# Graph attention over sorted edges: the next batch's maxima and left factors are worked out inside the current batch's messages, message weights are kept in PSUM, slot numbers are staged a batch ahead

**Trace summary.** How to read it: one execution, slowest core, us unless ns; L and a number is a source line. 1 busy time by engine, 2 the same in 40 slices (tenths; PEclk the granted TensorE clock), 3 DMA queues, 4 the chain that set the end, 5 groups by cost and what they waited for, 6 DMA issues and landing times. The chain is left out here.

```text
span 4349.3 us, 68500 instructions
## 1 busy us (share of the span) xinstructions
PE 2554.7 (59%) x15059; PEld 2018.6 (46%) x15059; DVE 3092.3 (71%) x8003; ACT 1980.1 (46%) x6009; POOL 2099.0 (48%) x2038
## 2 busy tenths in 40 slices
PE   0011157453666666666666666666666437999996
PEld 0011124232444444444444444444444337999996
DVE  7998987746666666666666666666666756888885
ACT  3000012252554555445554455554545445777774
POOL 0000000005777777777777777777777271222221
PEclk9975578676777777777777777777777558999998
DMA  2000000004444444444444444444444236777775
GB/s 74 0 0 0 0 29 28 15 0 135 130 131 131 129 129 127 134 128 129 127 127 132 128 129 128 128 132 129 127 129 128 76 139 191 211 209 217 210 210 163
DMA packets 257521, 502.29 MB, mean 115 GB/s; under 512 B 57260, under 2 KB 163574, under 8 KB 256704
## 3 DMA queue, kind: packets, MB, share of 16 engines
q0 software_dynamic: 107616, 268.44, 23.0%
q1 hardware_dynamic: 140896, 222.28, 16.0%
q10 hardware_dynamic: 8960, 11.04, 0.8%
HBM read 452.74 MB, written 54.33 MB: 117 GB/s over the span
## 5 line engine op out<-in xcount | busy, mean ns | idle before, releaser
L1054 POOL DMA_INDIRECT rows<-table,indices x1808 | 1808.4, 1000 | 1557.9 <-DMA indices<-columns 1008.4
L1250 PE MATMUL ps_sum<-rows,keys 128*128 128x265 f32 x3616 | 1122.5, 462 | 248.8 <-ACT rows L1082 243.7
L1250 PEld LDWEIGHTS ps_sum<-rows,keys 128*128 128x128 f32 x3616 | 781.4, 228 | 486.9 <-ACT rows L1082 213.2
L1082 ACT ACTIVATE rows<-rows 128x64 f32<-128x64 f32 x3616 | 908.1, 338 | 0.0
L1117 DVE TENSOR_TENSOR_SCAN ps_hr<-lane_breaks,ps_hr 16x512 f32<-16x512 f32 x113 | 137.5, 1217 | 473.2 <-PE ps_hr L1226 468.2
L1178 DVE SCALAR_TENSOR_TENSOR acc<-acc,scale,part 128x65 f32 x1808 | 399.5, 283 | 66.5 <-DVE part L1171 17.8
L1675 POOL DMA_INDIRECT sums<-acc,token_i x112 | 179.4, 1601 | 552.0 <-DVE acc L1750 525.3
L1238 PE MATMUL ps_turned<-identb,in_row_t 128*128 128x128 bf16 x1808 | 232.3, 269 | 290.1 <-DVE rows L1140 209.2
L1078 ACT ACTIVATE keys<-ps_turned 128x512 f32<-128x512 bf16 x452 | 265.4, 587 | 264.0 <-PE ps_turned L1238 263.3
L1171 DVE TENSOR_TENSOR part<-ps_sum,scale 128x260 f32<-128x260 f32 x452 | 193.8, 429 | 240.0 <-issue 238.7
L1238 PEld LDWEIGHTS ps_turned<-identb,in_row_t 128*128 128x128 bf16 x1808 | 154.7, 118 | 408.4 <-DVE rows L1140 169.5
(11 more groups left out here) (346 smaller groups left out, 3951.9 us busy)
## 6 DMA issues: line engine op xcount, KB each, us to landing
acc<-in_L_ffn_W_dram SPq DMA_DIRECT2D x112, 1024.0 KB, 5.5
ranks<-ranks_kept SPq DMA_DIRECT2D x113, 512.0 KB
rows<-table,indices POOLq DMA_INDIRECT x1808
acc<-in_slots SPq DMA_DIRECT2D x56, 258.0 KB
table<-acc ACTq DMA_DIRECT2D x49, 130.0 KB, 1.9
X<-in_x_dram SPq DMA_DIRECT2D x6, 1024.0 KB
breaks_kept<-breaks SPq DMA_DIRECT2D x4, 1024.0 KB, 7.1
lane_breaks<-breaks_kept SPq DMA_DIRECT2D x113, 32.0 KB
```

The lines of the kernel that those rows point to most:

```text
L1054: pool.indirect_dma_start(rows[:, u, t, 0:TW], None, table, bass.IndirectOffsetOnAxis(indices[:, u, t:t + 1], 0)).then_inc(S[f"gathered{u} ...
L1082: act.activation(heads[:, t, h, 0:HD], heads[:, t, h, 0:HD], ACT.Copy, scale=heads[:, t, h, HD:HP]).then_inc(S["last_messages_made"], 1)
L1250: ins = pe.matmul(ps_sum[:, g, 0:TW + HEADS + 1], in_row[:, g * GT + k, :], rows[:, u, g * GT + k, 0:TW + HEADS + 1], start=(k == 0), stop ...
```

**Old kernel.**

| | us |
|---|---|
| time, median of 3 runs (4347.1 to 4348.9) | 4347.49 |
| the profiled execution, its own time | 4351.1 |
| its span in the profile | 4349.3 |
| POOL busy over the span | 2099.0 (48%) |
| DVE busy over the span | 3092.3 (71%) |
| POOL L1054, the indirect DMAs, x1808 | 1808.4 |
| DVE L1185, its half of the messages, x452 | 310.1 |

**Reference program.**

```python
h = (x @ W).reshape(n, NHEAD, OUT_FEATS)
h_l = (a_l * h).sum(-1)
h_r = (a_r * h).sum(-1)
e = h_l[row] + h_r[col]
e = jnp.where(e > 0, e, ALPHA * e)          # ALPHA = 0.2
m = jax.ops.segment_max(e, row, num_segments=n)
ex = jnp.exp(e - m[row])
denom = jax.ops.segment_sum(ex, row, num_segments=n)
att = ex / (denom[row] + 1e-16)
msg = att[:, :, None] * h[col]
out = jax.ops.segment_sum(msg, row, num_segments=n)
```

**Patch.** TensorE turns the next batch's `h_r`, turns its maxima and spreads its `h_l` in groups 2 and 3 of the current batch; VectorE runs the two scans of the next batch in group 2, and adds the sums of the batch before behind each message instead of ahead of it. ScalarE copies the next batch's `h_r` at the end of group 1. The weights that VectorE's messages are multiplied by are copied from SBUF into free columns of the `ps_sum` banks, and L1185 reads them there. SyncE stages the slot numbers of batch n + 1 ahead of its other transfers of batch n.

```diff
--- before.py
+++ after.py
@@ -999,11 +999,12 @@
             ps_turned = pb(s2, "ps_turned", [P, G], BF16)
             so_far = ps_hr[0:LANES, :]
             ps_sum = pb(s2, "ps_sum", [P, GP, 512])
+            weights = ps_sum[:, :, 320:320 + VT * HEADS].rearrange("p g (k h) -> p g k h", k=VT)
             ps_left = ps_left_bank[:, 0:BT * 3 * HEADS].rearrange("p (t q h) -> p t q h", t=BT, h=HEADS)
             ps_top = ps_top_bank[:].rearrange("p (k l) -> p k l", k=GT)[:, :, 0:LANES].rearrange("p k (h g) -> p k h g", h=HEADS)
             names = ([f"indices_staged{u}" for u in range(RING)] + [f"gathered{u}" for u in range(RING)] + [f"breaks_in{u}" for u in range(RING)] +
                      ["ranks_in", "in_row_t_made", "left_copied", "hr_copied", "hr_turned", "so_far_made", "in_group_made", "left_spread", "top_turned", "slot_chain2",
-                      "below_made", "extras_made", "exp_made", "acc_cleared", "in_row_turned", "in_row_kept", "messages_made", "last_messages_made", "summed", "row_chain", "delta_made",
+                      "below_made", "extras_made", "exp_made", "weights_kept", "acc_cleared", "in_row_turned", "in_row_kept", "messages_made", "last_messages_made", "summed", "row_chain", "delta_made",
                       "scale_made", "carried", "part_made", "acc_added", "ready"])
             S = {n: sem(n) for n in names}
             block = s2.enter_context(nc.Block())
@@ -1025,16 +1026,25 @@
             def exists(n):
                 return not isinstance(n, int) or 0 <= n < NP
 
+            def following(i, u):
+                return (i, u + 1) if u + 1 < RING else (i + 1, 0)
+
             def heads_of(u):
                 return rows[:, u, :, 0:TW].rearrange("p t (h c) -> p t h c", h=HEADS)
 
             @block.sync
             def _(sp):
+                def stage(i, u):
+                    wait(sp, f"gathered{u}", i * 16 * BT)
+                    sp.sem_inc(waits_passed, 1)
+                    sp.dma_start(indices[:, u, :], columns[:, bass.ds(i * RING + u, 1), :].rearrange("p a k -> p (a k)")).then_inc(S[f"indices_staged{u}"], 16)
+
+                stage(0, 0)
+
                 def step(i, u):
                     n = i * RING + u
-                    wait(sp, f"gathered{u}", i * 16 * BT)
-                    sp.sem_inc(waits_passed, 1)
-                    sp.dma_start(indices[:, u, :], columns[:, bass.ds(n, 1), :].rearrange("p a k -> p (a k)")).then_inc(S[f"indices_staged{u}"], 16)
+                    if exists(n + 1):
+                        stage(*following(i, u))
                     wait(sp, "in_group_made", n - RING + 1)
                     sp.sem_inc(waits_passed, 1)
                     sp.dma_start(breaks[:, u, 0:G], breaks_kept[bass.ds(n, 1), :, :].rearrange("a h (g t) -> (a h g) t", g=GP)).then_inc(S[f"breaks_in{u}"], 16)
@@ -1061,14 +1071,16 @@
                     wait(act, "acc_added", n * GP * HEADS)
                     act.activation(scale[:], delta[:], ACT.Exp).then_inc(S["scale_made"], 1)
 
+                def keep_hr(i, u):
+                    wait(act, f"gathered{u}", (i + 1) * 16 * BT)
+                    wait(act, "hr_turned", i * RING + u)
+                    act.activation(hr_kept[:].rearrange("p k h g -> p g k h"), heads_of(u)[:, :, :, HD].rearrange("p (g k) h -> p g k h", g=GP), ACT.Copy).then_inc(S["hr_copied"], 1)
+
+                keep_hr(0, 0)
+
                 def step(i, u):
                     n = i * RING + u
                     heads = heads_of(u)
-                    wait(act, f"gathered{u}", (i + 1) * 16 * BT)
-                    wait(act, "hr_turned", n)
-                    act.activation(hr_kept[:].rearrange("p k h g -> p g k h"), heads[:, :, :, HD].rearrange("p (g k) h -> p g k h", g=GP), ACT.Copy).then_inc(S["hr_copied"], 1)
-                    if exists(n - 1):
-                        scales(n - 1)
                     wait(act, "below_made", n + 1)
                     act.activation(heads[:, :, :, HD], below[:], ACT.Exp).then_inc(S["exp_made"], 1)
                     wait(act, "exp_made", n + 1)
@@ -1076,11 +1088,15 @@
                         wait(act, "in_row_turned", n * GP + g + 1)
                         wait(act, "summed", (n - 1) * GP + g + 1)
                         act.activation(in_row[:, g * GT:(g + 1) * GT, :].rearrange("p k r -> p (k r)"), ps_turned[:], ACT.Copy).then_inc(S["in_row_kept"], 1)
+                        if g == 0 and exists(n - 1):
+                            scales(n - 1)
                         for k in range(VT, GT):
                             t = g * GT + k
                             for h in range(HEADS):
                                 act.activation(heads[:, t, h, 0:HD], heads[:, t, h, 0:HD], ACT.Copy,
                                                scale=heads[:, t, h, HD:HP]).then_inc(S["last_messages_made"], 1)
+                        if g == 1 and exists(n + 1):
+                            keep_hr(*following(i, u))
                 turns(act, step)
                 scales(NP - 1)
 
@@ -1177,32 +1193,40 @@
                         a = acc[:, bass.ds(b, 1), h * HP:(h + 1) * HP].rearrange("p a c -> p (a c)")
                         dve.scalar_tensor_tensor(a, a, scale[:, 0, h, g:g + 1], part[:, g % 2, h, :], ALU.mult, ALU.add).then_inc(S["acc_added"], 1)
 
+                def keep_weights(n, u):
+                    wait(dve, "exp_made", n + 1)
+                    dve.tensor_copy(weights, heads_of(u)[:, :, :, HD].rearrange("p (g k) h -> p g k h", g=GP)[:, :, 0:VT, :]).then_inc(S["weights_kept"], 1)
+
                 def messages(n, u, g):
                     heads = heads_of(u)
                     if g == 0:
-                        wait(dve, "exp_made", n + 1)
+                        wait(dve, "weights_kept", n + 1)
                     t = g * GT
                     dve.tensor_tensor(heads[:, t:t + VT, :, 0:HD], heads[:, t:t + VT, :, 0:HD],
-                                      heads[:, t:t + VT, :, HD:HP].broadcast_to([P, VT, HEADS, HD]), ALU.mult).then_inc(S["messages_made"], 1)
+                                      weights[:, g].unsqueeze(3).broadcast_to([P, VT, HEADS, HD]), ALU.mult).then_inc(S["messages_made"], 1)
 
                 def step(i, u):
                     n = i * RING + u
-                    group_maxima(i, n, u)
+                    slot_steps(n, u)
                     if exists(n - 1):
                         row_steps(n - 1)
-                    slot_steps(n, u)
+                    keep_weights(n, u)
                     for g in range(GP):
+                        messages(n, u, g)
                         if exists(n - 1):
                             add_sums(n - 1, g)
-                        messages(n, u, g)
                         if exists(n + 1):
                             copy_left(n + 1, g)
+                            if g == 2:
+                                j, w = following(i, u)
+                                group_maxima(j, n + 1, w)
                     if exists(n + 1):
                         row_masks(n + 1)
                 for g in range(GP):
                     copy_left(0, g)
                 row_masks(0)
                 dve.memset(acc[:], 0.0).then_inc(S["acc_cleared"], 1)
+                group_maxima(0, 0, 0)
                 turns(dve, step)
                 row_steps(NP - 1)
                 for g in range(GP):
@@ -1212,36 +1236,51 @@
 
             @block.tensor
             def _(pe):
-                def step(i, u):
-                    n = i * RING + u
+                def spread_left(n):
                     wait(pe, "in_row_t_made", n + 1)
                     wait(pe, "left_copied", (n + 1) * GP)
                     wait(pe, "below_made", n)
                     for t in range(BT):
                         ins = pe.matmul(ps_left[:, t].rearrange("p q h -> p (q h)"), in_row_t[:, t * P:(t + 1) * P], left[:, t // GT, :], start=True, stop=True)
                     ins.then_inc(S["left_spread"], 1)
+
+                def turn_hr(n):
                     wait(pe, "hr_copied", n + 1)
                     wait(pe, "in_group_made", n)
                     for k in range(GT):
                         ins = pe.transpose(ps_hr[0:LANES, k * P:(k + 1) * P], hr_kept[:, k].rearrange("p h g -> p (h g)"), ident[:])
                     ins.then_inc(S["hr_turned"], 1)
+
+                def turn_top(n):
                     wait(pe, "in_group_made", n + 1)
+                    wait(pe, "below_made", n)
                     for k in range(GT):
                         ins = pe.transpose(ps_top_bank[:, k * P:(k + 1) * P], in_group[:, k * P:(k + 1) * P], ident[:])
                     ins.then_inc(S["top_turned"], 1)
+
+                def turn_in_row(n, g):
+                    wait(pe, "in_row_kept", n * GP + g)
+                    for k in range(GT):
+                        t = g * GT + k
+                        ins = pe.transpose(ps_turned[:, k * P:(k + 1) * P], in_row_t[:, t * P:(t + 1) * P], identb[:])
```

(25 more changed lines are left out.)

**Forecast.** The prediction took GpSimd's indirect DMAs to bound the batches before and after the change. From 4347 us it took 92 for shorter DMAs and added back 20 for the mask: 4275 us, 8 times in 10 between 4255 and 4335.

**After the run.** The kernel needs nearly the same time, 0.44% more.

| | before | changed |
|---|---|---|
| time, median of 5 runs (lowest to highest), us | 4348.54 (4347.1 to 4349.73) | 4367.27 (4363.76 to 4372.39) |
| profiled execution, its own time, us | 4351.1 | 4363.76 |
| its span, us | 4349.3 | 4361.9 |
| mean period of a batch, us | 20.89 | 21.00 |

The changed kernel takes 1.0044 times the time of before, 95% interval 1.003 to 1.0057: slower, by about 19 us. The mean period is worked out from the starts of one instruction (the copy of `found`) in 100 successive batches of the timeline.

The account below looks back on a forecast made before the run.

Parts of the forecast that it names:

- The sign: Whole kernel: chances of 0.83 for faster, 0.09 for within 0.2% and 0.08 for slower.
- GpSimd sets the pace of the kernel before at 20.9 us per batch, waiting for nobody: GpSimd's indirect DMAs in the 113 batches: 1001 ns each plus a 305 ns issue gap, x 16 = 20.9 us per batch.
- The other engines keep up with room: Engines beside GpSimd: ScalarE waits about 1.0 us per batch for rows, so their own chain is near 20 us.
- The reordered chain is some 3 us shorter: Other engines' chain: VectorE's 4.1 us wait removed, less the new left-factor wait, so it fits under GpSimd's 20.1 us.
- A product with both operands in SBUF holds GpSimd up, and one with its weights in PSUM does not: Message product L1185 beside indirect DMAs: 1.51 us against 0.95; mean 1001 to 950 ns saves 92 us over 1808 DMAs.
- the reordering worth almost nothing alone: VectorE's wait ahead of the scans is off the path setting the end, so reordering and earlier slot numbers alone gain almost nothing.
- Part of it stays: Mask L1105 (755 ns, bf16) may still hold GpSimd up, by an estimated 0.2 us per batch, 20 us.
- floor of 20.1 us: GpSimd's batch time after the change: 1.255 us x 16 = 20.1 us.
- sum of 4275 us: Whole kernel's forecast time: 4347 - 92 + 20 = 4275 us.
- The tail stays within a few us: The stretch behind the last gather: its length stays within a few us.
- ScalarE holding back groups 2 and 3 until the next rows have landed: Rival: chain from landed rows through exponents takes 21.6 us instead of under 20, about 4425 us; slower had chance 0.08.

**Why the prediction was wrong.**

The prediction was 4275 us (4255 to 4335), faster; measured were 4367.27 us against 4348.54 us, slower by 0.44% (0.30% to 0.57%).

**The main cause.** The changed kernel is slower because it put the spreading of the next batch's left factors, which waits for VectorE's row masks, ahead of the current batch's last sums on TensorE. In one batch TensorE stood still for 3.31 us there, and the sums then ran with a granted clock of 0.54, in 3.66 us instead of 2.06. The other engines wait for these sums: VectorE 1.45 us per batch ahead of its row steps, GpSimd for a free buffer. The batch period became 21.00 us, against 20.89 before. With the spreading moved behind the sums and nothing else changed the kernel took 4293.57 us, 74 us less. With the order kept and TensorE busy during most of the wait, so that the last sums ran at a granted clock of 1.00, it took 4295.22 us. These two runs show the cause, and that taking away the low clock alone is enough. They explain why the forecast gain did not come. The sign is a closer matter: 85 of 100 batches had a mean period of 20.74 us, under the 20.89 of before, and 15 took 22.2 to 22.5 us, because there the low clock reached into one more group of sums. Why it did so in just these was not settled. And 7.0 of the 12.6 us by which the profiled spans differ lie ahead of the first row steps.

In both of these kernels GpSimd paced, as the prediction had it for the changed kernel, and their times lie inside its range.

**Step by step.**

- *GpSimd sets the pace of the kernel before at 20.9 us per batch, waiting for nobody.* Right: the mean period was 20.89 us.
- *The other engines keep up with room: ScalarE waits about 1.0 us per batch for rows, so their chain is near 20 us.* Wrong, and a failed step. The 1.0 us is a mean; in 37 of 103 batches in the middle of the stage it did not wait at all. With only the weights in PSUM added to the kernel before, GpSimd was faster, ScalarE waited 0.0 us for rows, and the period was still 20.7 us; the time was 4344.4 us. So the room was 0.2 us, or by estimate 0.4 us without the 0.2 us copy that this kernel adds, and not 1.0 us. The trace of before shows why the wait was no measure of it. The lines of the timeline around one of those waits:

```profile
2200.39 2.06 PE L1250 MATMUL ps_sum<-rows,keys 128*128 128x265 f32 x8 [0.74 <-ACT rows L1082]
...
2201.43 0.33 ACT L1069 ACTIVATE hr_kept<-rows 128x64 f32<-128x64 f32 x1 [1.09 <-DMA rows<-table,indices]
...
2202.29 0.55 PE L1221 MATMUL ps_left<-left,in_row_t 128*128 128x12 bf16 x16
...
2202.69 0.60 PE L1226 MATMUL ps_hr<-ident,hr_kept 128*16 128x128 f32 x4
```

ScalarE waited 1.09 us for the rows and was done at 2201.76, but TensorE, which turns its result, was still at the sums of the batch before (until 2202.45) and at the left factors, and came to it at 2202.69. Some 0.9 us of the 1.09 us were not on the path. The batch periods of before fit this: where ScalarE waited for no rows they were 20.6 us on average, most of them 20.3 to 20.9.

- *The reordered chain is some 3 us shorter (VectorE's wait of 4.1 us ahead of the scans goes, a wait for the left factors comes) and fits under GpSimd's 20.1 us.* Wrong, and the main failed step. The wait did go (453.4 to 63.5 us over 110 batches). The new wait for the left factors was counted on VectorE only, where it is small: 158.9 us stand ahead of L1142, which reads them, over 110 batches, and only 62.5 us of that are the left factors' (the rest is described in the last section). TensorE's standing still ahead of it, the sums queued behind it, the half clock that followed, and the 1.45 us that VectorE waits for those sums were not counted: a sum matmul went from 462 to 518 ns, 170 us more of TensorE's time in all (1122.5 to 1292.8 us).
- *A product with both operands in SBUF holds GpSimd up, and one with its weights in PSUM does not; 92 us less 20 us.* Right in mechanism and nearly in size for GpSimd: its indirect DMAs fell from 1808.4 to 1741.6 us, 67 us. With the weights in PSUM alone, the rest of the kernel as before, the mean of one fell from 1001 to 971 ns. The Trainium skill (SBUF — State Buffer, section "Who interferes with whom") says that a VectorE instruction with two SBUF inputs contends with a GpSimd instruction that reads SBUF. The trace agrees: 1.51 us beside such a product before, and 0.95 us, the mean of 223, beside the one that reads PSUM after. But a mean over the old order was not the price in the new one. With the new order and the weights in SBUF the indirect DMA took 1089 ns and the kernel 4511.98 us, where the prediction had the reordering worth almost nothing alone; in the new order the PSUM weights are worth 145 us, in the old one 7 us, since there the other engines' 20.7 us take over.
- *Part of it stays, because the row mask holds GpSimd up as well, about 0.2 us per batch.* Right: between 1300 and 3000 us the DMAs' time above their undisturbed 0.955 us was 0.78 us per batch before and 0.18 us after, and most of what was left was beside the mask. But the prediction's floor of 20.1 us left this term out while its sum of 4275 us had it in: 20.1 + 0.2 makes 20.3 us, and in the kernel with the spreading moved back, where GpSimd paced, it was 20.35 us. That kernel stays 19 us above 4275: its indirect DMAs fell by 58 us (1808.4 to 1750.7) where the sum had 72, and the rest of the 19 us was not followed.
- *The tail stays within a few us.* Wrong, and smaller: from the start of the last gather to the end of the stage it was 36.6 us, and 45.7 us after the change. With the spreading moved back it was 38.2 us, so it is the same lag of the other engines behind GpSimd seen at the end, and no further cost of its own.
- *ScalarE holding back groups 2 and 3 until the next rows have landed*, the way to the slower side that was named, at 4425 us, did not happen: it waited 14.3 us for rows in 109 batches. That the other engines' chain paces was right; the wait that made it long was another, and the path through it was not foreseen.

The prediction had the sum for GpSimd and no sum for the chain that takes over once GpSimd is faster. In the order of before the two were a few tenths of a us apart.

**What to carry to other kernels.**

When the engine that paces is made faster, the next chain has to be priced in the new order, engine by engine: a wait on a side engine is not slack of the chain, and a mean period can hide a few long batches that decide the sign. In a program with a fixed order, work that waits for another engine belongs behind work whose operands are there; here TensorE's standing still was paid twice, once as 3.3 us and once as the lower clock of what followed, and filler work in the wait was worth 72 us of 4367. Indirect DMAs issued by GpSimd can be lengthened by VectorE instructions that read two SBUF operands, and by how much depends on what stands beside them.

**What was not expected of the hardware.**

- An indirect DMA on GpSimd took 0.95 us undisturbed and up to 2.56 us beside a scan followed by a 0.66 us product with two SBUF operands. Moving one of the two operands to PSUM took this away; the new order with both left in SBUF cost 160 us (4511.98 against 4351.49 us), though it only moves work. Why the DMA is lengthened by more than the product takes stays open.
- The instruction DMA queue moved more in the changed kernel. The page's rows for it, before and after:

```profile
q14 instruction: 34, 0.28, 0.0%
```

```profile
q14 instruction: 209, 1.71, 0.1%
```

The four other kernels have 209 packets as well. The loop over three batches is run again 35 times, and 175 packets are five for each. In the changed kernel and in both of the faster ones VectorE stands still once per turn of the loop without a releaser, for 2.2 to 3.1 us in nearly every turn, ahead of L1142, which reads the left factors:

```profile
2239.48 0.36 DVE L1142 TENSOR_REDUCE left_slot<-ps_left 128x64 f32<-128x192 f32 x1 [3.00 <-issue]
```

With the new order and the weights in SBUF the stop is 3.0 to 3.5 us. But the kernel of before with nothing but the weights in PSUM also has the 209 packets, and no such stop on VectorE. So that the stop is the fetching of instructions is a guess that the counts do not carry by themselves, and its price was not tried. In the changed kernel VectorE's wait for the sums (2.1 us in the other batches) is absent in such a batch, so most of it is hidden; in the two faster kernels the stop is there too and the pace is still GpSimd's.
